# Reordering instructions at four places of a fused attention and windowed-FFN kernel

## The diff under test

Four places are touched. In the global attention, GpSimd's first gating multiply of the batch before (`gated(n - 1, 0)`) goes ahead of the two copies for the batch after (`duplicate_q`, `duplicate_k`), and VectorE's second gate (`silu`) goes from the end of the batch to a place ahead of `normalise`. In the draining steps of each windowed layer, the FFN's first slice of sequence 0 (`normalise`, `scale_h`, `up`, `gelus`) is put in: `normalise` ahead of the third step's `add_x`, `scale_h` ahead of the copies of the fourth step, `up` ahead of that step's `weighted`, and `gelus` behind its copies. At the end of the first FFN, the second layer's first rotation (`begin` on VectorE) goes ahead of the last `gated` slice. TensorE's wait for the updated x of the layer before moves from ahead of the second step to the `turn_q` of that step.

```diff
         def batch(n, p, cur, nxt, prev):        # GpSimd
+            if prev:
+                gated(n - 1, 0)
             if nxt:
                 duplicate_q(n + 1)
             if nxt:
                 duplicate_k(n + 1)
-            if prev:
-                gated(n - 1, 0)
...
             M(7, 2)                             # VectorE
+            if nxt:
+                silu(n + 1, 1 - p, 1, BANK_OF["gate", 1])
             if prev:
                 normalise(n - 1, norm)
             M(7, 3)
             if prev:
                 norm.add(dve.tensor_copy(xtok[:, bass.ds((n - 1) * TT, TT), :], y[:]))
-            if nxt:
-                silu(n + 1, 1 - p, 1, BANK_OF["gate", 1])
...
             else:                               # TensorE, turn_q
+                pe.wait_ge(x_out.sem, x_out.at(n // B * B - 1, 2))
                 pe.wait_ge(qT_ready.sem, qT_ready.tile(n, t - 1, 1))
...
             yield                               # TensorE, step
+            if there(P_LAG[0]) and not there(P_LAG[1]):
+                pe.wait_ge(cw_loaded.sem, cw_loaded.at(n // B - 1, CW))
+                up(n - B, 0, 0)
             if there(PV_LAG):
                 weighted(*back(n, t, PV_LAG))
...
         def ffn(n, b, final):                   # TensorE
-            up(n, b, 0)
             if b > 0:
+                up(n, b, 0)
                 down(n - 1, 1)
...
             def between(i):                     # TensorE
-                if i == 0:
-                    pe.wait_ge(x_out.sem, x_out.at(n0 - 1, 2))
...
+            last_probs = there(P_LAG[0]) and not there(P_LAG[1])   # ScalarE, step
+            if last_probs:
+                act.wait_ge(cw_loaded.sem, cw_loaded.at(n // B - 1, CW))
+                scale_h(n - B)
             for r in range(2):
                 if there(P_LAG[r]):
                     keep_pT(*back(n, t, P_LAG[r]), r)
+            if last_probs:
+                gelus(n - B, 0)
...
                 divide(*back(n, t, DIV_LAG), 0)  # VectorE, step
+            if there(DIV_LAG) and not there(MAX_LAG):
+                normalise(n - B)
             yield
...
-            gated(n, 2)                         # VectorE, ffn
             if b == B - 1 and not final:
                 dve.wait_ge(tab_ready.sem, tab_ready.at((n + 1) // B, 6))
                 dve.sem_inc(passed, 1)
                 begin((n + 1) // B, step)
+            gated(n, 2)
...
-                if i == FIRST_RESULT:           # VectorE, between
-                    normalise(n0)
```

More of the change, by code:

```diff
@@ L1461, in tensor @@
             yield from over_tiles(pe, l, step, between, True)
-            pe.wait_ge(cw_loaded.sem, cw_loaded.at(l, CW))
             for b in range(B):
@@ L1543, in ffn @@
         def ffn(n, b, final):
-            gelus(n, 0)
+            if b > 0:
+                gelus(n, 0)
             gelus(n, 1)
@@ L1556, in scalar @@
             yield from over_tiles(act, l, step, begun=True)
-            act.wait_ge(cw_loaded.sem, cw_loaded.at(l, CW))
-            scale_h(n0)
             for b in range(B):
```

## The computation

```python
# global attention, 8 query heads, 2 key/value heads, D = 32
attn = softmax(rope(q) @ rope(k).T / sqrt(D)); out = attn @ v
out = out * silu(gate)
x = layernorm(x + out @ Wo)
x0 = x
for l in range(2):                      # windowed layers, 8 heads of 64, window 64
    h = shift_token(x)
    q, k, v = split(h @ wqkv)           # q, k are l2-normalised, scaled, rotated (xpos)
    x = x + local_attention(q, k, v) @ wo
    h = layernorm(shift_token(x)) * lg + lb
    a, g = split(h @ w1 + b1)           # 341 columns each
    x = x + (a * gelu(g)) @ w2 + b2
x = layernorm(x0 + x)
```

## The kernel as it stood

| | |
|---|---|
| measured time, median of three | 1106.53 us (1104.87 to 1107.99) |
| the profiled execution's own time | 1109.77 us |
| its span | 1108.0 us |
| PE (TensorE) busy | 1028.5 us, 93% |
| DVE (VectorE) busy | 891.5 us, 80% |
| ACT (ScalarE) busy | 751.5 us, 68% |
| POOL (GpSimd) busy | 544.6 us, 49% |
| mean granted TensorE clock | 0.979 of full speed |

### Profiler output for the unedited kernel

One profiled execution on the slowest core, in us unless ns is written; L12 is line 12 of the kernel. 1 busy time (PEld: TensorE's weight loads), 2 busy tenths in 40 slices (PEclk: granted clock), 3 DMA queues, 4 the chain that ended last, 5 costly groups with the idle time before them and its releaser, 6 DMA issues.

```text
span 1108.0 us, 28648 instructions
## 1 busy us (share of the span) xinstructions
PE 1028.5 (93%) x8896; PEld 623.3 (56%) x8896; DVE 891.5 (80%) x1608; ACT 751.5 (68%) x1949; POOL 544.6 (49%) x541
## 2 busy tenths in 40 slices
PE   5899999999999888999999988996999999998995
PEld 3545554555544334777767765443677776766442
DVE  2767879778797668999999985657999999996785
ACT  3556666666666537899999984234999999996344
POOL 5102021020111157898988862107888898882231
PEclk8899999999999988999999999998999999999998
DMA  6000000000000010111111111001111111110011
GB/s 184 1 11 2 11 11 0 10 0 10 10 0 1 1 39 20 30 40 31 36 36 30 38 29 41 1 0 49 30 31 39 29 37 35 31 38 12 0 29 48
DMA packets 62066, 28.63 MB, mean 26 GB/s; under 512 B 41098, under 2 KB 52148, under 8 KB 62004
## 3 DMA queue, kind: packets, MB, share of 16 engines
q1 hardware_dynamic: 61572, 27.66, 11.6%
q10 hardware_dynamic: 432, 0.20, 0.1%
HBM read 8.82 MB, written 2.10 MB: 10 GB/s over the span
## 4 chain that ended last, share of the span: by engine, by line
PE 45%; DVE 30%; issue 16%; ACT 4%; DVEq 2%; POOL 2%; DMA 1%; SPq 0%; ACTq 0%; POOLq 0%
DVE b_probs L1624 6%; PE ps_b L1395 6%; PE ps_a L388 5%; PE ps_a L398 5%; DVE b_rc L1584 5%; PE ps_a L408 5%; PE ps_a L411 4%; PE ps_b L1404 4%; PE ps_a L376 3%; DVE b_kT L1610 3%; DVE b_rs L1582 3%; DVE b_ss L1589 2%; PE ps_b L1238 2%; PE ps_a L367 2%; PE ps_a L419 1%
## 5 line engine op out<-in xcount | busy, mean ns | idle before, releaser
L1491 ACT ACTIVATE b_probs<-ps_b,b_bias,b_rn 128x128 f32<-128x128 f32 x512 | 226.4, 464 | 27.2 <-DVE b_bias L1603 27.1
L615 ACT ACTIVATE a_probs<-ps_a 128x512 f32<-128x512 f32 x256 | 147.4, 601 | 100.9 <-PE ps_a L398 99.7
L725 DVE TENSOR_REDUCE a_nmax<-ps_a 128x1 fp32r<-128x512 f32 x256 | 167.9, 684 | 54.7 <-PE ps_a L388 52.0
L1152 POOL TENSOR_TENSOR b_rn<-b_rn,b_mhalf 128x16 f32<-128x16 f32 x64 | 187.6, 2931 | 0.7 <-POOL b_rn L1147 0.7
L1238 PE MATMUL ps_b<-b_wqkv,b_hT 128*128 128x512 f32 x256 | 126.2, 617 | 5.3 <-DVE b_rs L1582 3.2
L1158 POOL TENSOR_TENSOR b_qk<-b_rc,b_rs 128x512 f32<-128x512 f32 x64 | 81.3, 1271 | 83.6 <-DVE b_rs L1582 83.5
L398 PE MATMUL ps_a<-a_qT,a_kT 97*128 97x512 f32 x256 | 117.7, 485 | 3.5 <-ACT a_probs L615 2.7
L388 PE MATMUL ps_a<-a_kT,a_qT 96*128 96x512 f32 x256 | 105.1, 443 | 4.3 <-DVE a_nmax L725 1.9
L270 POOL COPY a_q<-a_q 128x1024 f32<-128x1024 f32 x8 | 8.4, 1055 | 203.3 <-DVE a_q L745 203.3
L1491 ACT ACTIVATION_READ_ACCUMULATOR b_probs<-ps_b,b_bias,b_rn 128x1 f32 x512 | 107.9, 211 | 0.0
L1395 PE MATMUL ps_b<-c_hg,c_w 128*128 128x512 f32 (+1 forms) x192 | 90.4, 595 | 3.1 <-issue 2.1
(11 more groups left out here) (123 smaller groups left out, 2242.5 us busy)
## 6 DMA issues: line engine op xcount, KB each, us to landing
b_vmix<-b_v SPq DMA_DIRECT2D x128, 128.0 KB, 2.3
a_qT<-a_nmax SPq DMA_DIRECT2D x256, 0.5 KB, 1.9
a_xstage<-in_x SPq DMA_DIRECT2D x8, 256.0 KB, 2.8
out_x<-xtok SPq DMA_DIRECT2D x8, 256.0 KB, 2.3
b_wqkv<-in_wqkv SPq DMA_DIRECT2D x2, 768.0 KB, 5.4
c_w<-in_w SPq DMA_DIRECT2D x2, 341.0 KB
b_xpos<-in_xpos SPq DMA_DIRECT2D x1, 512.0 KB, 7.1
b_wo<-in_lwo SPq DMA_DIRECT2D x2, 256.0 KB, 5.5
```

What stands on the lines that cost most here:

```text
L615: act.activation(probs[:, h // G, h % G, t, :], ps[:, ST_BANK + i % NST, :], ACT.Exp, scale=SM_SCALE).then_inc(exp_ready.sem, 1)
L725: dve.tensor_reduce(nmax[:, h, t:t + 1], ps[:, S_BANK + t % 2, :], AX_X, ALU.max, negate=True).then_inc(max_ready.sem, 1)
L1152: pool.tensor_tensor(rn[:, t, :], rn[:, t, :], mhalf[:], ALU.pow).then_inc(rn_link.sem, 1)
L1491: act.activation(probs[:, t % 2, e, :], ps[:, S_BANK + r, a * P:(a + 1) * P], ACT.Exp, scale=rn[:, t, h:h + 1], bias=bias[:, t % 2, e:e + ...
```

## Forecast, written ahead of the run

TensorE was taken to bound the kernel where the change acts. The terms, -4.2 us (gating multiply), 0 (gate), +1.4 us (drains) and -0.5 us (layer change), sum to -3.3 us: 1103.2 us, range 1100.6 to 1106.2 us.

## Measured

Run time stayed within half a per cent, down by 0.19%.

Over 17 runs each, the changed kernel takes 1102.80 us (1101.08 to 1106.46) and the kernel before 1104.79 us (1103.20 to 1107.99). The ratio is 0.9981, 95% interval 0.9972 to 0.9990: 2.0 us less, with 1.1 to 3.1 us in the interval. Of each group of runs the medians are given; a difference in us is worked out from the ratio and its interval, which can come out some tenths of a us away from the difference of the medians.

The account below looks back on a forecast made before the run.

Parts of the forecast that it names:

- The gating multiply: Looped global-attention batches: moved off VectorE's first low-part subtraction, it shortens TensorE's gap by 0.7 us in six batches: -4.2 us.
- The moved gate: Global attention: it fills a wait of VectorE for GpSimd and releases nothing that TensorE waits for: 0.
- The FFN's slice in the drain: Windowed layers' drains: one `up` slice delays the second sequence's turn and its chain by 0.7 us: +1.4 us for both layers.
- The layer change: Between the layers: the x update and the sums of squares behind it come perhaps 0.5 us earlier: -0.5 us.
- The named way to the other side: Batches: something else ends TensorE's gap as late, only the drains' delay shows: 1110 us; slower by over 0.3%: chance 0.09.

## Review

### Why the prediction was right or wrong

The main cause of the measured 2.0 us is one move that wins about 5 us, less two that together give more than half of it back. The winning move takes GpSimd's gating multiply away from VectorE's first low-part subtraction, and 5.2 us of TensorE's waits in the looped batches are gone with it. With that multiply moved alone the kernel took 1100.24 us against 1105.57 us, 4.9 us less by the ratio of the runs, from which all differences here are taken. With the FFN's first slice in the drains alone it took 1107.07 us, 1.9 us more, and with the moves at the layer change alone 1108.28 us, 2.3 us more. The three add up to -0.7 us, each with an uncertainty of 1 to 2 us, which is compatible with the whole change's -2.0 us (-3.1 to -1.1).

- **The total.** The forecast was 1103.2 us, 3.3 us under the first median of 1106.53 us. The time is 1102.80 us, inside the range of 1100.6 to 1106.2 us, but the kernel before came to 1104.79 us over 17 runs, so the gain is 2.0 us (0.19%) and not 3.3. That the time comes within 0.4 us of the forecast is luck in part: the first median of the kernel before lay 1.7 us above its later one, and the terms were off in opposite directions, the multiply's gain too small and the layer change's sign wrong. A gain of over 0.3% had been given the higher chance, 0.48, and one within 0.3%, which came, 0.43.
- **The gating multiply: right, and a little undersized.** The forecast was that the multiply holds up VectorE's first low-part subtraction, and that TensorE's gap of 0.83 us behind it shrinks by 0.7 us in six batches, 4.2 us. The subtraction now takes 0.41 us in every batch in place of 1.24, TensorE's waits for the low parts in the looped batches went from 5.2 us to nothing, and a batch takes 45.25 us in place of 46.1: 6 x 0.85 = 5.1 us. The size was off because the second subtraction was taken as 1.41 us, from the first batch; in the changed loop it takes 1.22 us. The Trainium skill, "SBUF — State Buffer", section "Who interferes with whom", says that a VectorE instruction with two SBUF inputs contends with a GpSimd instruction that reads SBUF, and that a `tensor_reduce` never contends on trn2. The trace agrees: the subtraction (two SBUF inputs) went from 0.41 to 1.24 us beside the multiply, and the four maxima beside which the multiply now runs take 2.65 us together, where the same four took 2.66 us without it (below, first before, then after).

```profile
266.73 2.66 DVE L725 TENSOR_REDUCE a_nmax<-ps_a 128x1 fp32r<-128x512 f32 x4
...
261.21 2.65 DVE L725 TENSOR_REDUCE a_nmax<-ps_a 128x1 fp32r<-128x512 f32 x4
```

- **The moved gate: nothing was forecast, and nothing shows.** It takes its 0.68 us inside VectorE's wait for GpSimd ahead of the normalisation, which shrinks from 1.18 to 0.59 us, and TensorE's wait for the copies of x at the batch's end stays at 1.2 us at the longest. It was not run alone; the multiply and the FFN slice, each run alone, sum to -3.0 us, and the change without the layer change measured -2.8 us (-4.1 to -1.4), so no effect of the gate stands out of these uncertainties.
- **The FFN's slice in the drain: right mechanism and sign.** The forecast was that one `up` slice goes ahead of the second sequence's turn, and that the chain behind that turn (statistics, power, normalisation) then comes 0.7 us later per layer, 1.4 us in all. The chain kept its length, 5.23 us against 5.25, and its end came 0.56 us later in the first layer and 0.55 us in the second, 1.1 us in all at full clock. With the slice alone the time rose by 1.9 us (0.7 to 3.0), in runs whose mean granted clock was lower too, 0.984 in the median against 0.9855; how much of the 1.9 us that carries is not shown. TensorE had a gap to fill, 1.11 us, but what it did first there was not what the next long chain was waiting for.
- **The layer change: wrong.** The step said that the x update and the sums of squares behind it come perhaps 0.5 us earlier, a gain of 0.5 us. The last gating, which now stands behind the rotation, has to be done before the last matmuls that the update needs: VectorE waits 1.22 us for them, and the update comes only 0.08 us earlier (748.16 - 740.69 = 7.47 us after the layer's first projection, against 749.96 - 742.41 = 7.55 us before). And the step left TensorE's clock out. Two waits of 2.09 and 2.79 us became one of 4.68 us, after which, with these moves alone, the clock granted from 756 to 762 us was 0.52, which is nearly all at 1.2 GHz, and the next projection took 3.62 us in place of 1.88. With four matmuls that nobody reads put into that wait the clock stayed at 1.00 and the kernel took 1104.17 us against 1104.75 us before: the loss was gone. Over the timed runs the mean granted clock was 0.982 in the median with the wait empty and 0.988 with it filled, with 0.9855 and 0.986 for the kernel before beside them. The Trainium skill, "TensorE: Matmul & The Clock Gate", section "What's actually happening", says that the throttled state is the default and that activity releases it; the filled wait agrees. The old order is not safe either: the two profiled executions of the kernel before took 30.12 us, at full clock, and 33.05 us for the same five projections. In three other kernels with that order the clock fell earlier, behind the first wait, in one of them once more later, and the projections took 30.12, 30.13 and 31.74 us; the new order took 32.93 and 32.30 us.
- **The named way to the other side did not happen.** It was that something else ends TensorE's gap in the batches just as late; the gap closed, and no other wait of TensorE took its place.

What stays open: how much of the layer change's 2.3 us the whole change pays. Without it the change takes 2.8 us less than before (1.4 to 4.1), with it 2.0 us less (1.1 to 3.1). Open too is how the 1.9 us of the FFN's slice divide between the later chain and the clock. The two moves at the layer change were not run apart.

### What to carry to other kernels

Look for one instruction that has two lengths in the trace, and for what another engine runs beside the long one: moving that neighbour won 4.9 us here, where the moves on and around the busiest engine's own gaps lost 1.9 and 2.3 us. Before work is put into a gap, follow what the next long chain needs, and ask what the work delays; a filled gap is a loss if the chain starts later. And count TensorE's idle time in pieces: joining two short waits into a long one cost 2.3 us here, by the clock, where the earlier start brought 0.08 us. Where two kernels differ by a few us, compare the granted clock of their timed runs too, before a difference is put down to an edit.

### What the runs showed of the hardware

GpSimd's multiply of 1.27 us made a VectorE subtraction of two SBUF tensors three times as long (1.24 us for 0.41), and left four maxima, which read PSUM, at 2.65 us. After a wait of 4.68 us TensorE ran at half clock in both profiled executions that had it; after two waits of 2.09 and 2.79 us it did so in one execution of the kernel before and not in the other. That alone moves a run of the same kernel by 2.9 us at this one place, more than the whole change measures. In three more kernels with these waits the clock fell behind the first of them, which in two cost nothing, as the slower projection only used up the wait behind it. The kernel before took 1103.1 to 1104.7 us in runs with a mean granted clock of 0.988, and 1106.4 to 1109.8 us in those with 0.983.
